# One RK4 kernel on one core: the addend of each closing written in halves, two sums of the third evaluation moved to ScalarE and GpSimd, and one semaphore for each closing

## The chip, the core and the metric

The kernel runs on one core of a Trainium2 chip. The metric is the device time of one execution in microseconds (us). A core has TensorE (PE), whose weight loads are shown apart (PEld), VectorE (DVE), ScalarE (ACT), GpSimd (POOL) and SyncE (SP). Each engine works through its own instructions in order, and the engines wait for one another through semaphores.

## What is computed

A FitzHugh-Nagumo network of 512 units is integrated with RK4 over 256 time steps for a batch of 16 rows, and the result is added to the input. Cut to what matters:

```python
def _derivative(q, p, drive, coupling, bias):
    i_couple = jnp.tanh(q) @ coupling.T
    dq = q - q ** 3 / 3.0 - p + drive + i_couple + bias
    dp = EPSILON * (q + ALPHA - BETA * p)
    return (dq, dp)

def _rk4_step(q, p, drive, coupling, bias):
    dq1, dp1 = _derivative(q, p, drive, coupling, bias)
    dq2, dp2 = _derivative(q + 0.5 * DT * dq1, p + 0.5 * DT * dp1, drive, coupling, bias)
    dq3, dp3 = _derivative(q + 0.5 * DT * dq2, p + 0.5 * DT * dp2, drive, coupling, bias)
    dq4, dp4 = _derivative(q + DT * dq3, p + DT * dp3, drive, coupling, bias)
    q_next = q + DT / 6.0 * (dq1 + 2 * dq2 + 2 * dq3 + dq4)
    p_next = p + DT / 6.0 * (dp1 + 2 * dp2 + 2 * dp3 + dp4)
    return (jnp.clip(q_next, -CLAMP, CLAMP), jnp.clip(p_next, -CLAMP, CLAMP))

(_, _), q_trace_tbn = jax.lax.scan(scan_fn, (cond, cond), drive_tbn)   # 256 steps
x = x + jnp.swapaxes(q_trace_tbn, 0, 1)                                # x: (16, 256, 512)
```

Each step needs the one before it, and within a step each of the four derivatives needs the one before it.

## The kernel before

The 512 units lie as 4 blocks of 128 on the partitions, the 16 batch rows beside them, so one state is a tile of 128 partitions by 4 x 16 = 64 values. Its two halves (h = 0 and 1) are two blocks each, 128x32. The 256 steps are unrolled; nothing is scheduled by a planner, and the order of each engine is the order of the code. A step has four evaluations, called stages here, k = 0 to 3.

In a stage the tanh is taken at more than fp16 precision: `t_hi` is the tanh of a rough state in fp16, `t_lo` the rest of the full tanh. TensorE multiplies a split weight matrix by them: 16 `small` matmuls (`w_lo` times `t_hi`) as soon as `t_hi` is there, and then 16 `large` ones (`w_hi` times both parts). The sums of half 0 and half 1 lie in banks of their own, `g_ps`.

One stage goes round this loop:

1. VectorE closes the stage: `close_large` for half 0 and half 1 (`rough` = coupling sum times a constant + `pre`), then `close_small` for both halves (`q_ps`, in the last stage `q_raw`, adds the low part).
2. ScalarE (`tanhs`) takes `t_hi` of each half of `rough`, and the full tanh `tf_ps` of each half of `q_ps`.
3. VectorE (`split_tanh`) writes `t_lo` of each half; two instructions each, the second reads an accumulator.
4. TensorE's `large` matmuls for half 0 and then half 1 follow; each half raises `coupled[h]` at its end.

Beside this loop ScalarE squares `q_ps` (`sq`), VectorE forms the cubic term (`cubic`, written to `a_ps`, which the profile calls `tf_ps` after its bank) and then `prepare`: `pre` = `a_ps` times a constant + a base of the stage. `pre` is what the closing adds, so a closing needs both `pre` and the matmuls. The bases and the second variable (`r0`, `r_new`) are sums made up on GpSimd (`add`), of parts that ScalarE scales (`scaled`). Two of the sums are made on VectorE in stage k = 2: `v2`, needed for the next `r_new`, and `base3`, the base of stage 3. In stage 3 VectorE also forms `r_new`, and stage 0 opens with `clip_q`, which writes the step's result to `q_all`, and with `first_base`.

The profile leaves buffer numbers out: `v` is v2, `base` any of base0 to base3, `base_up` base0_up, `q_v` q1_v, `q_x` q2_x, `e` any of e0, e2, e3. The two banks of half 0 alternate between `g_ps` and `g_ps_odd` from stage to stage.

Of the kernel before, what the change touches and what calls it, by code (L numbers as in the profile page):

```python
# [8 lines left out]
ALU = mybir.AluOpType  # L9
# [6 lines left out]
H = 0.5 * DT  # L16
# [48 lines left out]
def build(nc, x, cond, coupling, bias, out):  # L65
    B, T, N = x.shape
# [13 lines left out]
    with ctx:  # L80
# [9 lines left out]
        def sems(name):  # L90
            return [sem(f"{name}{h}") for h in range(2)]
# [32 lines left out]
        r0 = sb("r0", [P, J, B])[:, :, :]  # L124
        r_new = sb("r_new", [P, J, B])[:, :, :]
        names = ("m_r", "e_r", "y_r", "m_q", "y_q", "e0", "e2", "base0", "base0_up", "lz", "base1", "b2", "base2", "e3", "eq",
                 "yi", "rz", "rv", "q1_m", "q1_v", "q1_c", "v2", "z", "base3")
        t = {name: sb(name, [P, J, B])[:, :, :] for name in names}

        g_banks = [[ps("g_ps0"), ps("g_ps0_odd")], [ps("g_ps1")]]  # L130
# [21 lines left out]
        y_turned, y_ready = sem("y_turned"), sem("y_ready")  # L152

        rough_ready, q_ready, th_ready, tf_ready = sems("rough_ready"), sems("q_ready"), sems("th_ready"), sems("tf_ready")
        tl_ready, a_ready, pre_ready, coupled = sems("tl_ready"), sem("a_ready"), sem("pre_ready"), sems("coupled")
        sq_ready = sem("sq_ready")
        q_clipped, r_clipped = sem("q_clipped"), sem("r_clipped")
        m_r_ready, e_r_ready, y_r_ready = sem("m_r_ready"), sem("e_r_ready"), sem("y_r_ready")
# [3 lines left out]
        e0_ready, e2_ready, lz_ready, b2_ready, e3_ready = (sem(f"{n}_ready") for n in ("e0", "e2", "lz", "b2", "e3"))  # L162
        base_ready = [sem(f"base{k}_ready") for k in range(K)]
        yi_ready, rz_ready, rv_ready, rn_ready = sem("yi_ready"), sem("rz_ready"), sem("rv_ready"), sem("rn_ready")
        v2_ready = sem("v2_ready")

        def half(ap, h):
            return ap[:, h * HJ:(h + 1) * HJ, :]
# [35 lines left out]
        def _(pe):  # L204
# [45 lines left out]
            def couple(n):  # L250
                for kh in range(2):
                    pe.wait_ge(th_ready[kh], n + 1)
                    for jh in range(2):
                        if kh == 0 and jh == 1:
                            pe.wait_ge(q_ready[jh], n + 1)
                        for j in range(jh * HJ, (jh + 1) * HJ):
                            for k in range(kh * HJ, (kh + 1) * HJ):
                                small(n, j, k)
                for jh in range(2):
                    for kh in range(2):  # L260
                        if jh == 0:
                            pe.wait_ge(tl_ready[kh], n + 1)
                        for j in range(jh * HJ, (jh + 1) * HJ):
                            for k in range(kh * HJ, (kh + 1) * HJ):
                                last = large(n, j, k)
                    last.then_inc(coupled[jh], 1)

            for step in range(T):
                c, s = divmod(step, CH)
# [10 lines left out]
        def _(act):  # L280
# [31 lines left out]
            for step in range(T):  # L312
                c, s = divmod(step, CH)
                n = K * step
                tanhs(n, 0)
                if step > 0:
                    act.wait_ge(rn_ready, step)
                square(q_ps, q_raw)
                act.wait_ge(q_clipped, step + 1)
                scaled(t["m_q"], q0_of(step), -LAM * MU).then_inc(m_q_ready, 1)  # L320
                act.wait_ge(r_clipped, step + 1)
                scaled(t["m_r"], r0, -LAM).then_inc(m_r_ready, 1)
                scaled(t["e_r"], r0, TWICE_R2[0] - 1.0).then_inc(e_r_ready, 1)
                scaled(t["y_q"], q0_of(step), R_GAIN[1]).then_inc(y_q_ready, 1)
                scaled(t["y_r"], r0, R_GAIN[0]).then_inc(y_r_ready, 1)
                if s == 4 and c + 1 < NCH:
                    take_x(c + 1, 0)

                tanhs(n + 1, 1)
                square(sq, q_ps)  # L330
                act.wait_ge(a_ready, n + 2)
                scaled(t["q1_m"], q_ps, TWICE_R2[2]).then_inc(q1_m_ready, 1)
                scaled(t["q1_c"], q_ps, 1.0).then_inc(q1_c_ready, 1)
                if s == 4 and c + 1 < NCH:
                    take_x(c + 1, 1)

                tanhs(n + 2, 2)
                square(sq, q_ps)
                act.wait_ge(q1_c_ready, step + 1)
                scaled(t["q1_v"], t["q1_c"], R_GAIN[2]).then_inc(q1_v_ready, 1)  # L340
                act.wait_ge(eq_ready, step + 1)
                scaled(t["z"], t["eq"], THIRD).then_inc(z_ready, 1)
                if s == 4 and c + 1 < NCH:
                    take_x(c + 1, 2)

                tanhs(n + 3, 3)
                square(sq, q_ps)
                if s == 4 and c + 1 < NCH:
                    take_x(c + 1, 3)

        @block.gpsimd
        def _(pool):
# [11 lines left out]
            for step in range(T):  # L364
# [31 lines left out]
                if step + 1 < T:  # L396
                    pool.wait_ge(yi_ready, m)
                    add(t["rz"], r0, t["yi"], rz_ready)
                    pool.wait_ge(v2_ready, m)
                    pool.wait_ge(rz_ready, m)  # L400
                    add(t["rv"], t["rz"], t["v2"], rv_ready)
                    pool.wait_ge(rn_ready, m)
                    pool.tensor_scalar(r0, r_new, r_bounds[:, 0:1], r_bounds[:, 1:2], ALU.min,  # L403
                                       ALU.max).then_inc(r_clipped, 1)

        @block.vector
        def _(dve):
# [70 lines left out]
            def prepare(n, k, step):  # L478
                dve.wait_ge(a_ready, n + 1)
                on, ready = ((t["base0_up"], base0_up_ready), (t["base1"], base_ready[1]), (t["base2"], base_ready[2]),  # L480
                             (t["base3"], base_ready[3]))[k]
                dve.wait_ge(ready, step + 1)
                dve.scalar_tensor_tensor(pre, a_ps, LAST_CUBE if k == K - 1 else -H * G_TIMES[k] / 3.0, on, ALU.mult,  # L483
                                         ALU.add).then_inc(pre_ready, 1)

            def with_q(dst, by, addend, ready):
                dve.scalar_tensor_tensor(dst, q_ps, by, addend, ALU.mult, ALU.add).then_inc(ready, 1)  # L487

            def close_large(n, k, h):
                if h == 0:  # L490
                    dve.wait_ge(pre_ready, n + 1)
                dve.wait_ge(coupled[h], n + 1)
                dve.scalar_tensor_tensor(half(rough, h), g_ps(n, h)[:, :, 0, :], G_TIMES[k], half(pre, h),  # L493
                                         ALU.mult, ALU.add).then_inc(rough_ready[h], 1)

            def close_small(n, k, step, h):
                dve.wait_ge(rough_ready[h], n + 2)
                if k == 1 and h == 0:
                    dve.wait_ge(q1_c_ready, step + 1)
                dst = half(q_raw, h) if k == K - 1 else half(q_ps, h)  # L500
                dve.scalar_tensor_tensor(dst, g_ps(n, h)[:, :, 1, :], G_TIMES[k] / LO, half(rough, h), ALU.mult,  # L501
                                         ALU.add).then_inc(q_ready[h], 1)
# [10 lines left out]
            for step in range(T):  # L513
                c, s = divmod(step, CH)
                for k in range(K):
# [9 lines left out]
                    if k == 0:  # L525
                        first_base(step)
                    cubic(n, k, step)
                    if k == 2 and step + 1 < T:
                        dve.wait_ge(q1_v_ready, step + 1)
                        with_q(t["v2"], R_GAIN[3], t["q1_v"], v2_ready)  # L530
                    if k == 3 and step + 1 < T:
                        dve.wait_ge(rv_ready, step + 1)
                        with_q(r_new, R_GAIN[4], t["rv"], rn_ready)
                    prepare(n, k, step)
                    if k == 2:
                        dve.wait_ge(z_ready, step + 1)
                        with_q(t["base3"], Q2_SHARE, t["z"], base_ready[3])
                    close_large(n, k, 0)
                    close_large(n, k, 1)
                    close_small(n, k, step, 0)  # L540
# [27 lines left out]
```

## Time and profile before

| | |
|---|---|
| three runs | 1607.34, 1608.37, 1608.40 us (median 1608.37) |
| the profiled execution, its own time | 1607.27 us |
| its span, first to last instruction | 1605.2 us (2.1 us lie around it) |
| VectorE busy | 1421.0 us, 89% |
| TensorE matmuls busy | 1197.8 us, 75% |
| ScalarE busy | 1099.9 us, 69% |
| GpSimd busy | 1025.1 us, 64% |
| TensorE's granted clock | 1.0 of full speed throughout |

All engines work in each other's gaps, so the shares say little: what counts is which wait ends last in each stage. In the rows below a time of start is in us from the start of the span. An instruction's time runs to the end of its write, and the next one on the same engine can begin before that; where two equal ones follow each other they are merged as x2, and the time given is that of both together.

### The profile page before, as it was taken

The page shows a single profiled execution, that of the slowest core. Times are in us where ns is not written, and L with a number is a line of the kernel's source. Part 1 is how long each engine was busy: PE and PEld are TensorE (multiplying, and loading weights), DVE is VectorE, ACT ScalarE, POOL GpSimd, SP SyncE. Part 2 cuts the span into 40 slices and gives each one's busy share as a digit, 9 for nine tenths or more (in the row PEclk, how much of TensorE's full clock was granted, in tenths as well). Part 3 has the DMA queues.
Part 4 walks back from the last instruction along what each step waited for, and adds up shares of the span by engine and source line. Part 5 has one row for each costly group of instructions (what it writes and reads, how often), then busy time and mean ns, then how long its engine had stood idle before and what let it go on. Part 6 is the DMA issues. An engine that isn't in the chain of part 4 may idle for free.

```text
span 1605.2 us, 93243 instructions
## 1 busy us (share of the span) xinstructions
PE 1197.8 (75%) x33045; PEld 1032.6 (64%) x33045; DVE 1421.0 (89%) x11685; ACT 1099.9 (69%) x7553; POOL 1025.1 (64%) x3331
## 2 busy tenths in 40 slices
PE   3777777777777777777777777777777777777776
PEld 3666666666666666666666666666666666666665
DVE  7888998888888989888888888888898988888987
ACT  3677667776667776676766676667777666767675
POOL 2666666666666666666666666666666666666664
DMA  1000000000000000000000000000000000000000
GB/s 48 4 17 17 17 9 12 17 17 17 17 4 17 17 17 17 9 12 17 17 17 17 4 17 17 17 17 5 16 17 17 17 17 4 17 17 17 10 5 15
DMA packets 9741, 23.82 MB, mean 15 GB/s; under 512 B 548, under 2 KB 552, under 8 KB 9272
## 3 DMA queue, kind: packets, MB, share of 16 engines
q1 hardware_dynamic: 9272, 17.86, 4.2%
q8 instruction: 258, 4.23, 1.1%
q14 instruction: 211, 1.73, 0.3%
HBM read 9.47 MB, written 8.39 MB: 11 GB/s over the span
## 4 chain that ended last, share of the span: by engine, by line
DVE 66%; ACT 22%; issue 11%; DMA 0%; PE 0%; DVEq 0%; POOL 0%
ACT t_hilo L302 15%; DVE rough L493 15%; DVE t_hilo L460 13%; DVE pre L483 12%; DVE tf_ps L475 5%; ACT tf_ps L305 4%; DVE q_all L455 4%; DVE r_new L487 3%; DVE q_raw L501 3%; DVE tf_ps L473 3%; DVE y_nat L510 2%; DVE t_lo_top L460 2%; DVE q_ps L501 2%; ACT hd L290 1%; ACT q_m L297 0%
## 5 line engine op out<-in xcount | busy, mean ns | idle before, releaser
L242 PE MATMUL g_ps<-t_hilo,w_lo 128*128 128x16 f16 x12288 | 550.3, 175 | 177.4 <-ACT t_hilo L302 162.1
L302 ACT ACTIVATE t_hilo<-rough 128x32 f16<-128x32 f32 x2048 | 374.8, 227 | 395.3 <-DVE rough L493 363.1
L242 PEld LDWEIGHTS g_ps<-t_hilo,w_lo 128*128 128x128 f16 x12288 | 449.7, 105 | 256.3 <-ACT t_hilo L302 249.1
L247 PE MATMUL g_ps<-t_hilo,w_hi 128*128 128x32 f16 x12288 | 505.6, 189 | 0.0
L247 PEld LDWEIGHTS g_ps<-t_hilo,w_hi 128*128 128x128 f16 x12288 | 409.3, 105 | 8.1
L242 PE MATMUL g_ps_odd<-t_hilo,w_lo 128*128 128x16 f16 x4096 | 251.8, 177 | 206.0 <-ACT t_hilo L302 199.1
L460 DVE CUSTOM_DVE_ANT_1 t_hilo<-tf_ps,t_hilo 128x32 f16<-128x32 f32 x2048 | 307.4, 188 | 99.6 <-ACT tf_ps L305 34.3
L242 PEld LDWEIGHTS g_ps_odd<-t_hilo,w_lo 128*128 128x128 f16 x4096 | 188.8, 106 | 282.7 <-ACT t_hilo L302 282.7
L403 POOL TENSOR_SCALAR r<-r_new,r_bounds 128x64 f32<-128x64 f32 x255 | 100.2, 393 | 301.8 <-DVE r_new L487 301.8
L493 DVE SCALAR_TENSOR_TENSOR rough<-g_ps,pre 128x32 f32<-128x32 f32 x1536 | 254.4, 188 | 11.7 <-issue 1.8
L305 ACT ACTIVATE tf_ps<-q_ps 128x32 f32<-128x32 f32 x1536 | 209.8, 180 | 1.0 <-DVE q_ps L501 0.8
L501 DVE SCALAR_TENSOR_TENSOR q_ps<-g_ps,rough 128x32 f32<-128x32 f32 x1280 | 208.6, 196 | 0.6 <-issue 0.4
L247 PE MATMUL g_ps_odd<-t_hilo,w_hi 128*128 128x32 f16 x4096 | 201.9, 190 | 0.2 <-DVE t_lo_top L460 0.2
L483 DVE SCALAR_TENSOR_TENSOR pre<-tf_ps,base 128x64 f32<-128x64 f32 x768 | 167.7, 218 | 9.3 <-DVE tf_ps L475 0.2
L475 DVE SCALAR_TENSOR_TENSOR tf_ps<-sq,q_ps 128x64 f32<-128x64 f32 x768 | 174.7, 228 | 0.0
L460 DVE DVE_READ_ACCUMULATOR2_ANT t_lo_top<- 128x1 f32 x2048 | 170.5, 83 | 0.0
L309 ACT ACTIVATE sq<-q_ps 128x64 f32<-128x64 f32 x768 | 167.8, 218 | 0.0
L362 POOL TENSOR_TENSOR rv<-rz,v 128x64 f32<-128x64 f32 x255 | 81.5, 319 | 113.2 <-DVE v L487 113.2
L247 PEld LDWEIGHTS g_ps_odd<-t_hilo,w_hi 128*128 128x128 f16 x4096 | 150.9, 106 | 0.3 <-DVE t_lo_top L460 0.3
L362 POOL TENSOR_TENSOR base<-q_all,e 128x64 f32<-128x64 f32 x255 | 99.8, 391 | 79.7 <-DVE q_all L455 79.7
L493 DVE SCALAR_TENSOR_TENSOR rough<-g_ps_odd,pre 128x32 f32<-128x32 f32 x512 | 98.2, 192 | 27.0 <-DVE pre L483 2.0
L297 ACT ACTIVATE q_m<-q_ps 128x64 f32<-128x64 f32 x256 | 57.4, 224 | 78.7 <-DVE tf_ps L475 78.7
(81 smaller groups left out, 2283.2 us busy)
## 6 DMA issues: line engine op xcount, KB each, us to landing
x_nat<-in_x SPq DMA_DIRECT2D x32, 256.0 KB
out<-y_nat SPq DMA_DIRECT2D x32, 256.0 KB
c_nat<-in_L_cond_coupling SPq DMA_DIRECT2D x1, 1024.0 KB, 5.4
cond_nat<-in_cond SPq DMA_DIRECT2D x1, 32.0 KB, 5.2
bias_nat<-in_L_cond_bias SPq DMA_DIRECT2D x1, 2.0 KB
```

The costliest lines, as they stand in the source:

```text
L242: return pe.matmul(g_ps(n, j // HJ)[:, j % HJ, 1, :], w_lo[:, k, j * P:(j + 1) * P], t_hilo[n % 2][:, k, 0, :], start=(j % HJ == 0 and k = ...
L247: return pe.matmul(g_ps(n, j // HJ)[:, j % HJ, :, :], w_hi[:, k, j * P:(j + 1) * P], t_hilo[n % 2][:, k, :, :], start=False, stop=(k == J ...
L302: act.activation(t_hi(n, h), half(rough, h), ACT.Tanh, scale=one_over_s).then_inc(th_ready[h], 1)
L305: act.activation(half(tf_ps, h), half(q_raw, h) if k == 0 else half(q_ps, h), ACT.Tanh, scale=one_over_s).then_inc(tf_ready[h], 1)
L309: act.activation(dst, src, ACT.Square, scale=one_over_s).then_inc(sq_ready, 1)
L362: pool.tensor_tensor(dst, a, b, ALU.add).then_inc(ready, 1)
L403: pool.tensor_scalar(r0, r_new, r_bounds[:, 0:1], r_bounds[:, 1:2], ALU.min, ALU.max).then_inc(r_clipped, 1)
L460: dve.tensor_tensor_reduce(t_lo(n, h), half(tf_ps, h), t_hi(n, h), LO, 0.0, ALU.subtract, ALU.max, t_lo_top[:, h:h + 1]).then_inc(tl_ready ...
L475: ins = dve.scalar_tensor_tensor(a_ps, sq, -LAST_EDGE if k == K - 1 else -3.0, q_ps, ALU.add, ALU.mult)
L483: dve.scalar_tensor_tensor(pre, a_ps, LAST_CUBE if k == K - 1 else -H * G_TIMES[k] / 3.0, on, ALU.mult, ALU.add).then_inc(pre_ready, 1)
L493: dve.scalar_tensor_tensor(half(rough, h), g_ps(n, h)[:, :, 0, :], G_TIMES[k], half(pre, h), ALU.mult, ALU.add).then_inc(rough_ready[h], 1)
L501: dve.scalar_tensor_tensor(dst, g_ps(n, h)[:, :, 1, :], G_TIMES[k] / LO, half(rough, h), ALU.mult, ALU.add).then_inc(q_ready[h], 1)
```

## The change

It has three parts.

- **`pre` in halves.** `prepare` writes `pre` as two VectorE instructions of 128x32 in place of one of 128x64.
- **Stage 2's sums.** `v2` and `base3` are no longer formed by VectorE. ScalarE scales `q_ps` twice (`q2_v`, `q2_x`) after its `z`, once the cubic of stage 2 is done (`a_ready`). GpSimd adds: `ru` = `rz` + `q1_v`, `rv` = `ru` + `q2_v`, `base3` = `z` + `q2_x`. `close_small` of half 0 in stage 2, which overwrites `q_ps`, now waits for `q2_x_ready`.
- **One semaphore per closing.** `close_large` waited for `pre_ready` and `coupled[0]` at half 0 and for `coupled[1]` at half 1. Now each half waits for `closable[h]` alone, which the half of `pre` and TensorE's half both raise by one.

```diff
@@ scalar, stage 2
                 act.wait_ge(eq_ready, step + 1)
                 scaled(t["z"], t["eq"], THIRD).then_inc(z_ready, 1)
+                act.wait_ge(a_ready, n + 3)
+                scaled(t["q2_v"], q_ps, R_GAIN[3]).then_inc(q2_v_ready, 1)
+                scaled(t["q2_x"], q_ps, Q2_SHARE).then_inc(q2_x_ready, 1)
@@ gpsimd
                     add(t["rz"], r0, t["yi"], rz_ready)
-                    pool.wait_ge(v2_ready, m)
+                    pool.wait_ge(q1_v_ready, m)
                     pool.wait_ge(rz_ready, m)
-                    add(t["rv"], t["rz"], t["v2"], rv_ready)
+                    add(t["ru"], t["rz"], t["q1_v"], ru_ready)
+                    pool.wait_ge(q2_v_ready, m)
+                    pool.wait_ge(ru_ready, m)
+                    add(t["rv"], t["ru"], t["q2_v"], rv_ready)
+                pool.wait_ge(q2_x_ready, m)
+                pool.wait_ge(z_ready, m)
+                add(t["base3"], t["z"], t["q2_x"], base_ready[3])
@@ tensor, couple
-                    last.then_inc(coupled[jh], 1)
+                    last.then_inc(closable[jh], 1)
@@ vector, prepare
-                dve.scalar_tensor_tensor(pre, a_ps, LAST_CUBE if k == K - 1 else -H * G_TIMES[k] / 3.0, on, ALU.mult,
-                                         ALU.add).then_inc(pre_ready, 1)
+                for h in range(2):
+                    dve.scalar_tensor_tensor(half(pre, h), half(a_ps, h), LAST_CUBE if k == K - 1 else -H * G_TIMES[k] / 3.0,
+                                             half(on, h), ALU.mult, ALU.add).then_inc(closable[h], 1)
@@ vector, close_large
-                if h == 0:
-                    dve.wait_ge(pre_ready, n + 1)
-                dve.wait_ge(coupled[h], n + 1)
+                dve.wait_ge(closable[h], 2 * (n + 1))
@@ vector, close_small
+                if k == 2 and h == 0:
+                    dve.wait_ge(q2_x_ready, step + 1)
@@ vector, the step
-                    if k == 2 and step + 1 < T:
-                        dve.wait_ge(q1_v_ready, step + 1)
-                        with_q(t["v2"], R_GAIN[3], t["q1_v"], v2_ready)
...
-                    if k == 2:
-                        dve.wait_ge(z_ready, step + 1)
-                        with_q(t["base3"], Q2_SHARE, t["z"], base_ready[3])
```

VectorE's order in stage 0 of a step, from the base of the stage to the closings, before:

```order
L466 SCALAR_TENSOR_TENSOR base_up<-q_all,e 128x64 [waits q_clipped,e0_ready]
L473 SCALAR_TENSOR_TENSOR tf_ps<-q_ps,q_all 128x4x16 [waits q_clipped,sq_ready]
L483 SCALAR_TENSOR_TENSOR pre<-tf_ps,base_up 128x64 [waits base0_up_ready,a_ready]
L493 SCALAR_TENSOR_TENSOR rough<-g_ps,pre 128x32 [waits coupled0,pre_ready]
L493 SCALAR_TENSOR_TENSOR rough<-g_ps,pre 128x32 [waits coupled1]
L501 SCALAR_TENSOR_TENSOR q_ps<-g_ps,rough 128x2x16 [waits rough_ready0]
```

The same place of VectorE in the changed kernel:

```order
L476 SCALAR_TENSOR_TENSOR base_up<-q_all,e 128x64 [waits q_clipped,e0_ready]
L483 SCALAR_TENSOR_TENSOR tf_ps<-q_ps,q_all 128x4x16 [waits q_clipped,sq_ready]
L494 SCALAR_TENSOR_TENSOR pre<-tf_ps,base_up 128x32 [waits base0_up_ready,a_ready]
L494 SCALAR_TENSOR_TENSOR pre<-tf_ps,base_up 128x32
L502 SCALAR_TENSOR_TENSOR rough<-g_ps,pre 128x32 [waits closable0]
L502 SCALAR_TENSOR_TENSOR rough<-g_ps,pre 128x32 [waits closable1]
L512 SCALAR_TENSOR_TENSOR q_ps<-g_ps,rough 128x2x16 [waits rough_ready0]
```

`pre` became two instructions, the second without a wait, and the first closing waits for one semaphore in place of two.

VectorE's order in stage 2, from the cubic (written to `tf_ps`) to the first `q_ps`, before:

```order
L475 SCALAR_TENSOR_TENSOR tf_ps<-sq,q_ps 128x4x16 [waits sq_ready]
L487 SCALAR_TENSOR_TENSOR v<-q_ps,q_v 128x64 [waits q1_v_ready]
L483 SCALAR_TENSOR_TENSOR pre<-tf_ps,base 128x64 [waits base2_ready,a_ready]
L487 SCALAR_TENSOR_TENSOR base<-q_ps,z 128x64 [waits z_ready]
L493 SCALAR_TENSOR_TENSOR rough<-g_ps,pre 128x32 [waits coupled0,pre_ready]
L493 SCALAR_TENSOR_TENSOR rough<-g_ps,pre 128x32 [waits coupled1]
L501 SCALAR_TENSOR_TENSOR q_ps<-g_ps,rough 128x2x16 [waits rough_ready0]
```

The same place in the changed kernel:

```order
L485 SCALAR_TENSOR_TENSOR tf_ps<-sq,q_ps 128x4x16 [waits sq_ready]
L494 SCALAR_TENSOR_TENSOR pre<-tf_ps,base 128x32 [waits base2_ready,a_ready]
L494 SCALAR_TENSOR_TENSOR pre<-tf_ps,base 128x32
L502 SCALAR_TENSOR_TENSOR rough<-g_ps,pre 128x32 [waits closable0]
L502 SCALAR_TENSOR_TENSOR rough<-g_ps,pre 128x32 [waits closable1]
L512 SCALAR_TENSOR_TENSOR q_ps<-g_ps,rough 128x2x16 [waits q2_x_ready,rough_ready0]
```

The two sums are gone from this stretch, and the first `q_ps` has a second wait.

ScalarE's order in stage 2 of the changed kernel, up to the first tanh of stage 3:

```order
L309 ACTIVATE sq<-q_ps 128x64
L297 ACTIVATE q_v<-q_c 128x64 [waits q1_c_ready]
L297 ACTIVATE z<-eq 128x64 [waits eq_ready]
L297 ACTIVATE q_v<-q_ps 128x64 [waits a_ready]
L297 ACTIVATE q_x<-q_ps 128x64
L302 ACTIVATE t_hilo<-rough 128x2x16 [waits rough_ready0]
```

Before, `t_hilo` followed `z`; the two between them are new. TensorE's order is unchanged.

## Rows read from the trace of the kernel before

**Rows 1.** The page's chain that ended last, by engine and by line.

```profile
DVE 66%; ACT 22%; issue 11%; DMA 0%; PE 0%; DVEq 0%; POOL 0%
ACT t_hilo L302 15%; DVE rough L493 15%; DVE t_hilo L460 13%; DVE pre L483 12%; DVE tf_ps L475 5%; ACT tf_ps L305 4%; DVE q_all L455 4%; DVE r_new L487 3%; DVE q_raw L501 3%; DVE tf_ps L473 3%; DVE y_nat L510 2%; DVE t_lo_top L460 2%; DVE q_ps L501 2%; ACT hd L290 1%; ACT q_m L297 0%
```

**Rows 2.** Timeline, stage 0 of one step: start, length, engine, line, instruction.

```profile
800.35 0.61 PE L247 MATMUL g_ps<-t_hilo,w_hi 128*128 128x32 f16 x16
...
800.45 0.23 DVE L473 SCALAR_TENSOR_TENSOR tf_ps<-q_ps,q_all 128x64 f32<-128x64 f32 x1
...
800.71 0.22 DVE L483 SCALAR_TENSOR_TENSOR pre<-tf_ps,base_up 128x64 f32<-128x64 f32 x1
...
800.97 0.29 DVE L493 SCALAR_TENSOR_TENSOR rough<-g_ps,pre 128x32 f32<-128x32 f32 x2
...
801.20 0.35 ACT L302 ACTIVATE t_hilo<-rough 128x32 f16<-128x32 f32 x2
```

**Rows 3.** Timeline, stage 1 of the same step.

```profile
801.78 0.19 DVE L460 CUSTOM_DVE_ANT_1 t_hilo<-tf_ps,t_hilo 128x32 f16<-128x32 f32 x1
...
802.15 0.22 DVE L483 SCALAR_TENSOR_TENSOR pre<-tf_ps,base 128x64 f32<-128x64 f32 x1
802.16 0.38 PE L247 MATMUL g_ps<-t_hilo,w_hi 128*128 128x32 f16 x8
...
802.42 0.19 DVE L493 SCALAR_TENSOR_TENSOR rough<-g_ps_odd,pre 128x32 f32<-128x32 f32 x1
...
802.57 0.19 DVE L493 SCALAR_TENSOR_TENSOR rough<-g_ps,pre 128x32 f32<-128x32 f32 x1
802.65 0.37 ACT L302 ACTIVATE t_hilo<-rough 128x32 f16<-128x32 f32 x2 [0.16 <-DVE rough L493]
802.68 0.19 DVE L501 SCALAR_TENSOR_TENSOR q_ps<-g_ps_odd,rough 128x32 f32<-128x32 f32 x1
```

**Rows 4.** Timeline, stage 2 of the same step.

```profile
803.26 0.18 DVE L460 CUSTOM_DVE_ANT_1 t_hilo<-tf_ps,t_hilo 128x32 f16<-128x32 f32 x1
...
803.37 0.23 DVE L475 SCALAR_TENSOR_TENSOR tf_ps<-sq,q_ps 128x64 f32<-128x64 f32 x1
803.37 0.26 ACT L297 ACTIVATE z<-eq 128x64 f32<-128x64 f32 x1
...
803.40 0.61 PE L247 MATMUL g_ps<-t_hilo,w_hi 128*128 128x32 f16 x16
...
...
803.82 0.32 POOL L362 TENSOR_TENSOR rv<-rz,v 128x64 f32<-128x64 f32 x1 [0.43 <-DVE v L487]
803.92 0.32 DVE L493 SCALAR_TENSOR_TENSOR rough<-g_ps,pre 128x32 f32<-128x32 f32 x2
...
804.16 0.32 DVE L501 SCALAR_TENSOR_TENSOR q_ps<-g_ps,rough 128x32 f32<-128x32 f32 x2
```

**Rows 5.** Timeline, stage 3 of the same step.

```profile
804.99 0.22 DVE L487 SCALAR_TENSOR_TENSOR r_new<-q_ps,rv 128x64 f32<-128x64 f32 x1
...
805.12 0.38 PE L247 MATMUL g_ps<-t_hilo,w_hi 128*128 128x32 f16 x8
...
805.53 0.19 DVE L493 SCALAR_TENSOR_TENSOR rough<-g_ps,pre 128x32 f32<-128x32 f32 x1
```

**Rows 6.** The tile `pre`: durations in ns (min/median/max), all executions.

```profile
L493 DVE SCALAR_TENSOR_TENSOR rough<-g_ps_odd,pre x512: 191/192/193, 29.0 to 1597.6; 128x32 f32<-128x32 f32 x171
L483 DVE SCALAR_TENSOR_TENSOR pre<-tf_ps,base_up x256: 223/224/226, 27.2 to 1592.9; 128x64 f32<-128x64 f32 x128
```

**Rows 7.** The tile `q_all`: its clips, first and last start in us.

```profile
L455 DVE SCALAR_TENSOR_TENSOR q_all<-q_raw,q_top,q_least x256: 283/285/286, 32.5 to 1598.1; 128x64 f32<-128x64 f32 x128
```

**Rows 8.** Timeline: two successive clips, and a stall in an earlier step.

```profile
278.45 0.23 DVE L473 SCALAR_TENSOR_TENSOR tf_ps<-q_ps,q_all 128x64 f32<-128x64 f32 x1 [0.21 <-issue]
...
799.89 0.28 DVE L455 SCALAR_TENSOR_TENSOR q_all<-q_raw,q_top,q_least 128x64 f32<-128x64 f32 x1
...
805.98 0.28 DVE L455 SCALAR_TENSOR_TENSOR q_all<-q_raw,q_top,q_least 128x64 f32<-128x64 f32 x1
```

More of the change, by code:

```diff
@@ L126, in build @@
         names = ("m_r", "e_r", "y_r", "m_q", "y_q", "e0", "e2", "base0", "base0_up", "lz", "base1", "b2", "base2", "e3", "eq",
-                 "yi", "rz", "rv", "q1_m", "q1_v", "q1_c", "v2", "z", "base3")
+                 "yi", "rz", "rv", "q1_m", "q1_v", "q1_c", "q2_v", "q2_x", "ru", "z", "base3")
         t = {name: sb(name, [P, J, B])[:, :, :] for name in names}
@@ L154, in build @@
         rough_ready, q_ready, th_ready, tf_ready = sems("rough_ready"), sems("q_ready"), sems("th_ready"), sems("tf_ready")
-        tl_ready, a_ready, pre_ready, coupled = sems("tl_ready"), sem("a_ready"), sem("pre_ready"), sems("coupled")
+        tl_ready, a_ready, closable = sems("tl_ready"), sem("a_ready"), sems("closable")
         sq_ready = sem("sq_ready")
@@ L164, in build @@
         yi_ready, rz_ready, rv_ready, rn_ready = sem("yi_ready"), sem("rz_ready"), sem("rv_ready"), sem("rn_ready")
-        v2_ready = sem("v2_ready")
+        ru_ready, q2_v_ready, q2_x_ready = sem("ru_ready"), sem("q2_v_ready"), sem("q2_x_ready")
         def half(ap, h):
@@ L398, in _ @@
                     add(t["rz"], r0, t["yi"], rz_ready)
-                    pool.wait_ge(v2_ready, m)
+                    pool.wait_ge(q1_v_ready, m)
                     pool.wait_ge(rz_ready, m)
-                    add(t["rv"], t["rz"], t["v2"], rv_ready)
+                    add(t["ru"], t["rz"], t["q1_v"], ru_ready)
[5 more added lines that the diff above has]
+                add(t["base3"], t["z"], t["q2_x"], base_ready[3])
+                if step + 1 < T:
                     pool.wait_ge(rn_ready, m)
```

## The prediction

> **What bounds the kernel now.** I read the page's chain first, then the timeline of one ordinary step, stage by stage, and last the durations by tile. The chain is almost all VectorE and ScalarE, and puts 15% on `rough`, 15% on `t_hilo` of ScalarE and 12% on `pre`, nothing on TensorE [rows 1]. It follows a release or the engine's own order one instruction at a time, so it cannot say by how much a parallel branch is shorter. For that the stages have to be laid side by side.
>
> A closing of half h needs TensorE's `large` matmuls of that half and `pre`. When does each half start, and what came just before?
>
> - Stage 1: TensorE's second half ends at 802.16 + 0.38 = 802.54 and half 1 starts at 802.57. `pre` ends at 802.37 and half 0 starts at 802.42 [rows 3]. Half 0 waits for `pre`, half 1 for TensorE.
> - Stage 2: TensorE ends at 803.40 + 0.61 = 804.01. Half 0 starts at 803.92, and as the pair takes 0.32 and one lasts about 0.19 [rows 6], half 1 starts near 804.05: behind TensorE again [rows 4].
> - Stage 3: TensorE ends at 805.12 + 0.38 = 805.50, half 1 starts at 805.53 [rows 5].
> - Stage 0: TensorE ends at 800.35 + 0.61 = 800.96. `pre` ends at 800.93, half 0 starts at 800.97, and the pair takes only 0.29, so half 1 starts near 801.07, some 0.08 after TensorE would have let it (800.96 + 0.03) [rows 2]. Here both halves wait for `pre`.
>
> Which half matters for the next stage? In stage 1 half 1 ends at 802.57 + 0.19 = 802.76, and the second tanh starts right behind it: the pair begins at 802.65 and takes 0.37, so with some 0.23 for one (from stage 0's pair: 0.35 for two) the second starts at 802.79 [rows 2, 3]. ScalarE is in order, so the full tanh, the split and `large` come behind that second tanh. And `large` is set by the split, not by when `small` began: the second split of stage 1 ends at 801.97 and TensorE's half 1 at 802.54, 0.57 later; in stage 2 it is 803.44 and 804.01, 0.57 again [rows 3, 4]. So in stages 1 to 3 the loop is: TensorE's half 1, closing of half 1, second tanh, full tanh, splits, `large`. `pre` and half 0 lie beside it. Only in stage 0 is `pre` on it.
>
> **The change part by part.**
>
> *Pre in halves, stage 0.* Now the cubic (ends 800.68) is followed by `pre` at 800.71, whole, 0.224 us, and half 0 starts 0.04 after its end [rows 2, 6]. No row shows a 32-wide `pre`, but `rough` is the same operation with the same kinds of tiles (one input in PSUM, one in SBUF), 32 wide: 0.192 us when it starts alone [rows 6]. The first half of `pre` then ends 0.032 sooner and so does the wait of half 0: 800.94 in place of 800.97. The second half of `pre` must not be in the way. Two 32-wide instructions start 0.11 apart (802.57 and 802.68) [rows 3]: second half at 800.82, ended at 801.01, so half 0 can be issued from 800.93 and half 1 from 801.05. Half 1 moves from about 801.08 to 801.05, again 0.03. TensorE would allow 800.99, so this is not capped. The tanh pair, the full tanh, the splits and stage 1's `large` all hang on these two and move by the same. Gain 0.032 x 256 stages = **8.2 us**. Bounds of the unseen price: nothing if a half of `pre` took as long as the whole, and 0.08, the point at which TensorE takes over, if it were free: 0 to 20 us. I take the nearest row, 0.032.
>
> *Pre in halves, stages 1 to 3.* Half 0 starts earlier (stage 1: `pre` half at 802.15, done 802.34, closing at 802.38 in place of 802.42), half 1 still waits for TensorE: second half of `pre` is done at 802.26 + 0.19 = 802.45, before 802.54. Cost 0, gain 0. What hides the extra instruction is that wait for TensorE, 0.09 us in stage 1; without it the extra start would cost 0.11 per stage.
>
> *Stage 2's sums off VectorE.* Two 64-wide instructions leave a stretch that ends in a wait for TensorE. `pre` can start at 803.37 + 0.23 + 0.03 = 803.63, its second half ends at 803.93, TensorE at 804.01 [rows 4]. The closing of half 1 gains at most the 0.01 between 804.04 and 804.05: 0 to 2.6 us, I take 0, which is inside the rows' rounding.
>
> *The same sums elsewhere.* ScalarE gets two 64-wide instructions. They wait for the cubic, 803.60, so start at about 803.64; with z's 0.26 for each and the second started 0.14 after the first, as the tanh pair's are (0.37 less 0.23), they are done by 804.04, and by 804.16 if they do not overlap at all [rows 3, 4]. Two things stand behind them. The tanh of half 0 needs ScalarE from 803.86 + 0.19 + 0.02 = 804.07 on; the second tanh, which counts, only from 804.26. And the first `q_ps` closing, at 804.16, now waits for `q2_x`. Both hold, with 0.12 us to spare, 0 without overlap. GpSimd gets two more adds of 0.32: `ru` needs nothing that VectorE or the new scalings make and takes the time in which GpSimd now waits for `v` (0.43 of idle time before `rv`) [rows 4]. `rv` and `base3` follow. Even if both began only behind `q2_x`, each 0.1 after the end of what it waits for, they would end at 804.46 and 804.88. `rv` is needed by `r_new` at 804.99, `base3` by stage 3's `pre` right behind that [rows 5]. Cost 0; if that cover went, whatever `base3` is late would stop stage 3's `pre`, closings and tanh one for one.
>
> *One semaphore per closing.* Half 0 starts 0.04 to 0.05 after `pre` ends though it has two waits [rows 2, 3], no more than half 1 needs behind TensorE with one wait (0.03). At most 0.01 to 0.02 in stages where half 0 does not count. 0.
>
> *Stalls.* The mean step is (1598.1 - 32.5) / 255 = 6.14 us, an ordinary one 805.98 - 799.89 = 6.09 [rows 7, 8]. The 0.05 between, 13 us in all, are now and then stalls of VectorE that no engine explains, such as the 0.21 of idle time put down to issue [rows 8]. Between cubic and second closing of stages 1 to 3 a stall is partly covered by the wait for TensorE, and that cover grows by about 0.05 (half `pre`, and in stage 2 two instructions fewer). If a third of the stalls fall there (15 of VectorE's 45 instructions of a step) and 0.05 of some 0.2 each is newly covered, that is 13 / 3 / 4 = **1.1 us**; bounds 0 to 3.
>
> Sum: 1607.3 (the profiled execution's own time, on which all of this is read) - 8.2 - 1.1 = **1598.0 us**. The median of three is 1.1 above that execution, the lowest run equal to it; I leave the forecast on the execution's own scale.
>
> **The rivals.**
>
> - *The chain is right: half 0 and `pre` set every stage.* Then stage 1 gains 0.04, stage 2 0.06 (803.92 to 803.86), stage 3 0.03, stage 0 0.03: 0.16 x 256 = 41 us, time 1566 us. For it: 27% of the chain on `rough` and `pre` [rows 1]. Against it: half 1 starts 0.03 behind TensorE in three stages, and 0.57 from split to TensorE's end whatever `small` did.
> - *It does nothing that can be measured.* A 32-wide `pre` in front of another lasts as long as a wide one, or half 1 waits for something else. 1605 to 1609 us.
> - *Slower: the second half of `pre` pushes the closings back.* In stage 0 half 0 can start at 800.71 plus two issue gaps. At 0.11 that is 800.93 and hidden; from 0.13 on it passes 800.97 and the change loses. If each half held VectorE for its whole 0.19, half 0 would start at 801.09 + 0.04, 0.16 later than now: 41 us, 1648 us. At a gap of 0.15 it would be 0.04: 10 us, 1618 us. Against it speak the 0.11 of 802.57 to 802.68 and the 0.10 within stage 0's pair (0.29 less 0.19) [rows 2, 3].
>   The rows show 32-wide instructions starting 0.11 apart. The Trainium skill, "VectorE: DVE Perf Modes", section on the TRN2 errata, says that each instruction pays a fixed latency, 120 cycles plus one per element from PSUM at 0.96 GHz, and that many small tiles pay it each time; by it, as an estimate, two halves take 0.317 us where one whole takes 0.192, 0.125 more per stage, 32 us over 256, which would speak against this change. The measured 0.11 from start to start decides here.
> - *Slower by ScalarE.* `q2_x` ends after 804.16 in some or all steps. By 0.1 in every step 26 us; by rows only a stall brings it there.
>
> **How the numbers follow.** Differences within 0.2%, 3.2 us, count as no change, which is about what a measurement of this kernel can tell. Chances: stage 0's 0.03, with or without the stalls, 0.70 (1593 to 1602); more than that, the chain's reading in whole or part, 0.08; no measurable change 0.13; slower 0.09 (second half 0.05, ScalarE or GpSimd 0.04). Faster by over 0.2%: 0.78. The range of the likeliest case alone is 1593 to 1602; with half of the cases of no change it holds 8 in 10 as 1592 to 1605.
>
> **What would show it.** Stage 0: `pre` halves of 0.19 starting 0.11 apart, half 0's closing 0.03 nearer to the cubic's start, half 1 0.11 behind it. Stages 1 to 3: half 1 still 0.03 behind TensorE's end, half 0 standing free before it. `q_x` ended before the first `q_ps` closing of stage 2, `base` (base3) well before stage 3's `pre`. An ordinary step of 6.06 us. I am wrong if the ordinary step is 6.09 or more, if stage 1 to 3 steps shrink too, or if the mean grows away from the ordinary step.

## The result, and the profile after

The changed kernel takes 1595.08 us (median of four, 1594.63 to 1595.10), the kernel before 1608.17 us (four runs, 1607.34 to 1608.40). The ratio is 0.9919, 95% interval 0.9903 to 0.9934: 13.1 us faster. The forecast was made on the scale of the profiled execution: 9.3 us off its 1607.3, to 1598.0 (range 1592 to 1605). On that scale the time went from 1607.27 to 1595.07 us, 12.2 less.

The page of the changed kernel: its span, and the chain that ended last.

```profile
span 1593.0 us, 94522 instructions
DVE 65%; ACT 26%; issue 8%; DMA 0%; PE 0%; POOL 0%; DVEq 0%
ACT t_hilo L302 16%; DVE pre L494 15%; DVE t_hilo L470 12%; DVE rough L502 11%; DVE tf_ps L485 5%; ACT tf_ps L305 4%; DVE q_all L465 4%; DVE r_new L498 3%; DVE tf_ps L483 3%; DVE q_raw L512 3%; DVE y_nat L521 2%; DVE q_ps L512 2%; DVE t_lo_top L470 2%; ACT hd L290 1%; ACT q_v L297 1%
```

The chain gives `pre` even more than before, 15% for 12% [rows 1]: it did not tell where the gain would be.

The timeline of the changed kernel, stage 0 of an ordinary step, which answers to [rows 2]:

```profile
788.13 0.29 DVE L465 SCALAR_TENSOR_TENSOR q_all<-q_raw,q_top,q_least 128x64 f32<-128x64 f32 x1
...
788.58 0.61 PE L247 MATMUL g_ps<-t_hilo,w_hi 128*128 128x32 f16 x16
...
788.69 0.23 DVE L483 SCALAR_TENSOR_TENSOR tf_ps<-q_ps,q_all 128x64 f32<-128x64 f32 x1
...
788.95 0.29 DVE L494 SCALAR_TENSOR_TENSOR pre<-tf_ps,base_up 128x32 f32<-128x32 f32 x2
...
789.17 0.29 DVE L502 SCALAR_TENSOR_TENSOR rough<-g_ps,pre 128x32 f32<-128x32 f32 x2
...
789.40 0.35 ACT L302 ACTIVATE t_hilo<-rough 128x32 f16<-128x32 f32 x2
```

From the cubic's start to the first closing it was 0.52 us and is now 0.48; to the first tanh 0.75, now 0.71. The two halves of `pre` last 0.29 together, and the closings follow 0.22 after the first of them.

Stage 1 of the same step, answering to [rows 3]:

```profile
789.98 0.19 DVE L470 CUSTOM_DVE_ANT_1 t_hilo<-tf_ps,t_hilo 128x32 f16<-128x32 f32 x1
...
790.35 0.29 DVE L494 SCALAR_TENSOR_TENSOR pre<-tf_ps,base 128x32 f32<-128x32 f32 x2
...
790.36 0.37 PE L247 MATMUL g_ps<-t_hilo,w_hi 128*128 128x32 f16 x8
...
790.58 0.19 DVE L502 SCALAR_TENSOR_TENSOR rough<-g_ps_odd,pre 128x32 f32<-128x32 f32 x1
...
790.77 0.19 DVE L502 SCALAR_TENSOR_TENSOR rough<-g_ps,pre 128x32 f32<-128x32 f32 x1
790.80 0.42 ACT L302 ACTIVATE t_hilo<-rough 128x32 f16<-128x32 f32 x2
```

Half 1 starts at 790.77, with TensorE's end at 790.73. Half 0 now starts 0.19 before it, where it was 0.15, and nothing comes of it: the tanh pair only gets longer (0.42 from 0.37), because its second waits for half 1 all the same.

Stages 2 and 3, answering to [rows 4, 5], and the next clip:

```profile
791.60 0.61 PE L247 MATMUL g_ps<-t_hilo,w_hi 128*128 128x32 f16 x16
...
791.84 0.22 ACT L297 ACTIVATE q_v<-q_ps 128x64 f32<-128x64 f32 x1
791.96 0.22 ACT L297 ACTIVATE q_x<-q_ps 128x64 f32<-128x64 f32 x1
792.06 0.38 DVE L502 SCALAR_TENSOR_TENSOR rough<-g_ps,pre 128x32 f32<-128x32 f32 x2
792.23 0.32 POOL L365 TENSOR_TENSOR rv<-ru,q_v 128x64 f32<-128x64 f32 x1
...
792.36 0.32 DVE L512 SCALAR_TENSOR_TENSOR q_ps<-g_ps,rough 128x32 f32<-128x32 f32 x2
792.50 0.32 POOL L365 TENSOR_TENSOR base<-z,q_x 128x64 f32<-128x64 f32 x1
...
793.20 0.22 DVE L498 SCALAR_TENSOR_TENSOR r_new<-q_ps,rv 128x64 f32<-128x64 f32 x1
...
793.32 0.37 PE L247 MATMUL g_ps<-t_hilo,w_hi 128*128 128x32 f16 x8
793.33 0.28 DVE L494 SCALAR_TENSOR_TENSOR pre<-tf_ps,base 128x32 f32<-128x32 f32 x2
...
793.73 0.19 DVE L502 SCALAR_TENSOR_TENSOR rough<-g_ps,pre 128x32 f32<-128x32 f32 x1
...
794.18 0.29 DVE L465 SCALAR_TENSOR_TENSOR q_all<-q_raw,q_top,q_least 128x64 f32<-128x64 f32 x1
```

`q_x` ends at 792.18, before the first `q_ps` closing at 792.36; `base` (base3) ends at 792.82, half a microsecond before stage 3's `pre`. From clip to clip the step is 6.05 us, before 6.09 [rows 8].

The clips of the changed kernel, answering to [rows 7]:

```profile
L465 DVE SCALAR_TENSOR_TENSOR q_all<-q_raw,q_top,q_least x256: 283/285/286, 32.5 to 1586.0; 128x64 f32<-128x64 f32 x128
```

The mean step is (1586.0 - 32.5) / 255 = 6.092 us, from 6.140. That is 0.048 less, 12.1 us in all, but the ordinary step gives only 0.033 of it, 8.4 us. The other 3.7 us are in the steps that are longer than an ordinary one. To have one measure for all kernels: I took the distances between clips from each trace, called the one at a fifth of their order the ordinary step, and summed what all 255 exceed it: the stalls.

### The profile page after: what moved, and what is told of

The parts are those of the page before. It is cut to its first block, busy times and chain, and to the rows that moved or that the text cites. A ratio compares the mean times of both kernels' runs of the same rounds, so it can differ in the third digit from the quotient of the medians.

```text
span 1593.0 us, 94522 instructions
## 1 busy us (share of the span) xinstructions
PE 1229.8 (77%) x33045; PEld 1066.5 (67%) x33045; DVE 1435.7 (90%) x12198; ACT 1214.9 (76%) x8065; POOL 1173.8 (74%) x3842
## 4 chain that ended last, share of the span: by engine, by line
DVE 65%; ACT 26%; issue 8%; DMA 0%; PE 0%; POOL 0%; DVEq 0%
ACT t_hilo L302 16%; DVE pre L494 15%; DVE t_hilo L470 12%; DVE rough L502 11%; DVE tf_ps L485 5%; ACT tf_ps L305 4%; DVE q_all L465 4%; DVE r_new L498 3%; DVE tf_ps L483 3%; DVE q_raw L512 3%; DVE y_nat L521 2%; DVE q_ps L512 2%; DVE t_lo_top L470 2%; ACT hd L290 1%; ACT q_v L297 1%
## 5 line engine op out<-in xcount | busy, mean ns | idle before, releaser
L242 PE MATMUL g_ps<-t_hilo,w_lo 128*128 128x16 f16 x12288 | 576.1, 176 | 152.1 <-ACT t_hilo L302 143.7
L242 PEld LDWEIGHTS g_ps<-t_hilo,w_lo 128*128 128x128 f16 x12288 | 473.5, 105 | 229.4 <-ACT t_hilo L302 224.6
L302 ACT ACTIVATE t_hilo<-rough 128x32 f16<-128x32 f32 x2048 | 409.3, 227 | 266.8 <-DVE rough L502 192.7
L242 PE MATMUL g_ps_odd<-t_hilo,w_lo 128*128 128x16 f16 x4096 | 260.1, 177 | 187.2 <-ACT t_hilo L302 183.3
L502 DVE SCALAR_TENSOR_TENSOR rough<-g_ps,pre 128x32 f32<-128x32 f32 x1536 | 269.2, 190 | 2.9 <-PE g_ps L247 0.6
L494 DVE SCALAR_TENSOR_TENSOR pre<-tf_ps,base 128x32 f32<-128x32 f32 x1536 | 220.0, 184 | 19.0 <-DVE tf_ps L485 0.4
L365 POOL TENSOR_TENSOR ru<-rz,q_v 128x64 f32<-128x64 f32 x255 | 81.4, 319 | 45.4 <-ACT q_v L297 44.1
L365 POOL TENSOR_TENSOR rv<-ru,q_v 128x64 f32<-128x64 f32 x255 | 81.1, 318 | 37.1 <-POOL ru L365 0.9
```

The costliest lines, as they stand in the source:

```text
L242: return pe.matmul(g_ps(n, j // HJ)[:, j % HJ, 1, :], w_lo[:, k, j * P:(j + 1) * P], t_hilo[n % 2][:, k, 0, :], start=(j % HJ == 0 and k = ...
L302: act.activation(t_hi(n, h), half(rough, h), ACT.Tanh, scale=one_over_s).then_inc(th_ready[h], 1)
L365: pool.tensor_tensor(dst, a, b, ALU.add).then_inc(ready, 1)
L494: dve.scalar_tensor_tensor(half(pre, h), half(a_ps, h), LAST_CUBE if k == K - 1 else -H * G_TIMES[k] / 3.0, half(on, h), ALU.mult, ALU.add ...
```

## Where the stalls are

In the kernel before, the longer steps are almost all those in which every 128th entry of VectorE's queue (the 64th, 192nd, ... of the trace) falls at certain places: 113 of the 255 steps hold such an entry, and 12.8 of the 13.4 us lie in them. Stand-alone waits count as entries: an instruction that waits for two semaphores keeps the one that the code names first, and the second is an entry of its own ahead of it. The places of a step with 56 entries in the kernel before, worked out from its trace, in order of time (place: what it is, and the us by which the step was longer when the 128th entry fell there; a dot: it never did; most places were hit once or twice, none more than three times, and the median is given):

```
 4:wait 0   5:t_lo_top 0   6:base_up .   7:wait 0.30   8:tf_ps 0.30   9:wait 0.14   10:pre 0.29
11:wait 0.13   12:rough 0.24   13:rough 0.16   14:q_ps 0.06   15:q_ps 0   16:t_hilo .   17 to 21: 0
22:pre 0.13   23:wait 0   24:rough 0.33   25:rough 0.25   26:wait .   27:q_ps 0.31   28:q_ps 0.24   29 to 35: 0   36:pre .
37:base 0.19   38:wait 0.16   39:rough .   40:rough 0.25   41:q_ps 0.17   42:q_ps 0.07   43 to 48: 0   49:r_new .
50:pre 0.12   51:wait 0   52:rough .   53:rough 0.26   54:q_raw 0.15   55:q_raw .   0 to 3: 0
```

The trace notes a wait when the queue handles it, so some stand one or two places ahead of their place in the code: the wait at 4 belongs to the `base_up` at 6, 19 to the `pre` at 22, 35 to 36 and 48 to 50. Read so, the costly places are the few entries right behind a stand-alone wait. Each closing of half 0 had such a wait in front (11, 23, 38, 51), and the change takes out all four.

## The experiments

Each experiment is compared with the kernel before in its own session, whose median was 1607.6 to 1608.1 us. The stalls are read from one profiled execution of each kernel.

| kernel | median us | ratio, 95% interval | ordinary step us | stalls us |
|---|---|---|---|---|
| before | 1608.2 | | 6.087 | 13.4 |
| the changed kernel | 1595.1 | 0.9919 (0.9903 to 0.9934) | 6.054 | 9.7 |
| halves_only | 1661.0 | 1.0330 (1.0316 to 1.0344) | 6.267 | 17.2 |
| semaphore_only | 1600.7 | 0.9956 (0.9942 to 0.9969) | 6.086 | 6.6 |
| sums_only | 1609.8 | 1.0010 (1.0001 to 1.0019) | 6.087 | 15.3 |
| after_56 | 1596.5 | 0.9929 (0.9915 to 0.9942) | 6.054 | 10.3 |
| in_step_idle | 1600.5 | 0.9957 (0.9944 to 0.9971) | 6.054 | 15.7 |
| in_step_exposed | 1602.0 | 0.9965 (0.9951 to 0.9978) | 6.054 | 16.6 |
| halves_and_semaphore | 1602.6 | 0.9970 (0.9958 to 0.9982) | 6.087 | 8.4 |
| halves_in_stage0 | 1593.2 | 0.9911 (0.9896 to 0.9926) | 6.054 | 7.9 |
| before_one_wait | 1596.8 | 0.9931 (0.9917 to 0.9945) | 6.087 | 3.1 |
| after_one_wait | 1589.4 | 0.9884 (0.9869 to 0.9899) | 6.054 | 4.1 |
| stage0_one_wait | 1589.0 | 0.9881 (0.9866 to 0.9896) | 6.054 | 4.0 |

### One part at a time

**halves_only** is the kernel before with

```diff
-                dve.scalar_tensor_tensor(pre, a_ps, ..., on, ALU.mult, ALU.add).then_inc(pre_ready, 1)
+                for h in range(2):
+                    dve.scalar_tensor_tensor(half(pre, h), half(a_ps, h), ..., half(on, h), ...).then_inc(pre_ready, 1)
...
-                if h == 0:
-                    dve.wait_ge(pre_ready, n + 1)
+                dve.wait_ge(pre_ready, 2 * n + 1 + h)
                 dve.wait_ge(coupled[h], n + 1)
```

> Only pre in halves; both closings wait for the half of pre and for TensorE, each by its own semaphore; stage 2's sums stay on VectorE. An ordinary step was 6.09 us before and 6.05 after. Theory 1 (stage 0 alone counts, 0.032 to 0.034 per step): the ordinary step falls to 6.05 to 6.06, with the whole of that gain; the total falls by 8.5 us give or take what the rare stalls of VectorE do (13 us before, 10 after). Theory 2 (the three parts each give a share): about a third, the ordinary step at 6.08. The second closing now has two waits, which may cost it up to 0.05 in each stage behind TensorE; if so the step is 6.09 or more, up to 0.2 longer.

It is 53 us slower. The timeline of halves_only, stage 1: TensorE's second half and the two closings.

```profile
776.67 0.38 PE L247 MATMUL g_ps<-t_hilo,w_hi 128*128 128x32 f16 x8
...
776.94 0.19 DVE L493 SCALAR_TENSOR_TENSOR rough<-g_ps_odd,pre 128x32 f32<-128x32 f32 x1
777.15 0.19 DVE L493 SCALAR_TENSOR_TENSOR rough<-g_ps,pre 128x32 f32<-128x32 f32 x1
```

TensorE ends at 777.05 and half 1 starts 0.10 later; with one wait it was 0.03 [rows 3]. The stand-alone wait for `coupled[1]` in front of it has to be served by the queue before the closing can be issued; the trace has it 0.065 us ahead of the closing. Some 0.07 in each of the three stages behind TensorE, less what stage 0 gains, make the 0.18 that the step grew. The expectation had named this cost as up to 0.05 per stage (it is 0.07), and an upper end of 0.2 for the step. So the halves do not pay with these two waits, and with one wait for each closing they do. One rival was not run: the two waits of half 1 in the other order, so that `coupled[1]` stays with the closing and the stand-alone wait is the one for `pre`, which ends earlier.

**semaphore_only** leaves `pre` whole; it raises `closable[0]`, and TensorE raises both:

```diff
-                                         ALU.add).then_inc(pre_ready, 1)
+                                         ALU.add).then_inc(closable[0], 1)
...
-                if h == 0:
-                    dve.wait_ge(pre_ready, n + 1)
-                dve.wait_ge(coupled[h], n + 1)
+                dve.wait_ge(closable[h], (2 - h) * (n + 1))
```

> Only the semaphore: pre whole, it raises the first half's semaphore alone, the closings have one wait each. Theory 1: the ordinary step stays at 6.09, since the first closing waits for pre in stage 0 anyway and does not count in stages 1 to 3, where it starts some 0.02 earlier. Theory 2: 0.02 to 0.05 in each of two stages, 10 us and more. The stalls may move the total by 3 us either way, as a step has 52 instructions of VectorE's queue in place of 56.

The ordinary step stays, as theory 1 has it, and yet the kernel is 7.2 us faster, all of it in the stalls (13.4 to 6.6), twice what the expectation allowed for them. Its clips, for the mean step of 6.112:

```profile
L455 DVE SCALAR_TENSOR_TENSOR q_all<-q_raw,q_top,q_least x256: 284/285/288, 32.9 to 1591.4; 128x64 f32<-128x64 f32 x128
```

**sums_only** is the changed kernel with whole `pre`, `pre_ready` and `coupled` as before.

> Only stage 2's sums on ScalarE and GpSimd. Theory 1: the ordinary step stays at 6.09 (at most 0.01 less, stage 2's pair of closings), the first closing of stage 2 starts 0.03 to 0.04 earlier and then waits beside TensorE. Theory 2: 0.06 per step, 15 us. The queue has 55 instructions per step, as in the changed kernel: if the stalls lost 3.7 us by where they fall and not by more cover, the total falls by about that here too.

The ordinary step stays and the total is 1.8 us longer, with 1.9 us more stalls. The guess that 55 entries per step would by themselves bring fewer stalls fell: this kernel has them too. The move brings one stand-alone wait more, for `q2_x`.

**halves_and_semaphore** is the kernel before with both of the first two edits, the sums left on VectorE.

> The changed kernel with stage 2's two sums still on VectorE: pre in halves and one semaphore per closing. Stage 0's gain of 0.034 needs both (with halves and two waits each, the step grew to 6.28). Theory 1: stage 0 as in the changed kernel, stages 1 and 3 too. In stage 2 VectorE has v, two halves of pre and base3 before the closings: 0.11 more than before with nothing to spare there, so the first closing starts near 0.05 to 0.1 later than before and the second moves from TensorE's end by 0.05 to 0.1: ordinary step 6.10 to 6.16, total 1605 to 1620. So the sums' move, worth nothing alone, would be what makes the halves pay. Theory 2 (the sums' move is worth nothing): 6.05, total near 1596.

The timeline of stage 2 in it: TensorE, the sum for base3 and the closings.

```profile
800.83 0.61 PE L247 MATMUL g_ps<-t_hilo,w_hi 128*128 128x32 f16 x16
...
801.28 0.21 DVE L488 SCALAR_TENSOR_TENSOR base<-q_ps,z 128x64 f32<-128x64 f32 x1
...
801.41 0.28 DVE L492 SCALAR_TENSOR_TENSOR rough<-g_ps,pre 128x32 f32<-128x32 f32 x2
```

TensorE ends at 801.44. The closings stand 0.10 apart, so half 1 starts near 801.51, 0.07 behind TensorE: VectorE is the bound here now. Stage 2 loses the 0.033 that stage 0 gains and the ordinary step is 6.087, a little under the 6.10 to 6.16 expected. So the sums' move, nothing by itself, is worth 1602.6 - 1595.1 = 7.5 us once `pre` is in halves.

**halves_in_stage0** is the changed kernel with `pre` whole in stages 1 to 3.

> The changed kernel with pre in halves in stage 0 alone; in stages 1 to 3 pre is whole and raises the first closing's semaphore. Theory 1 (only stage 0 counts): ordinary step 6.05, as in the changed kernel, the first closing of stages 1 to 3 up to 0.04 later without effect. With 52 entries per step and three fewer in the part of the step where a stall costs, the total is equal or 1 to 3 us less. Theory 2 (the first half matters in every stage): 0.03 to 0.04 in each of three stages lost, 20 us and more above the changed kernel.

The ordinary step is that of the changed kernel to the nanosecond. The first half's closing counts in stage 0 alone; the chain's reading (0.16 per step) is out. With three entries fewer the stalls are 1.8 us less, and so is the total.

### What the stalls follow

**after_56** adds one satisfied wait in front of stage 2's splits.

> The changed kernel with one more wait, on a semaphore raised long ago, in the idle time before stage 2's splits: 56 entries in VectorE's queue per step, as before, in place of 55. The work of a step is the same. The stalls sit at every 128th entry of the queue in both traces and cost nothing to 0.35 us by where in the step they fall. Theory A (the change gave more cover behind TensorE): the stalls stay near 10 us, the total within 1 us of the changed kernel. Theory B (other places were hit): the ordinary step stays 6.05 and the stalls go back towards 13 us, the total 2 to 4 us above the changed kernel.

1.4 us above the changed kernel, with 0.6 us more stalls: between what A and B expected. Neither the number of entries nor the place they shift to explains 3.7 us.

**in_step_idle** and **in_step_exposed** add waits on semaphores raised long ago, behind the wait for `tf_ready` in `split_tanh`:

```diff
                 dve.wait_ge(tf_ready[h], n + 1)
+                for extra in range(idle_waits(n, h)):
+                    dve.wait_ge(*done_long_ago[extra])
```

> The changed kernel with waits on semaphores raised long ago added to VectorE's queue, all in the idle time before the splits of stages 1 to 3, so that every step has exactly 64 entries (55 in the changed kernel). Every 128th entry of the queue, where the traces show the stalls, then falls at one and the same entry of every second step: here among the added waits before stage 1's splits, where the traces showed no cost. If the place in the step decides what a stall costs: the ordinary step stays 6.05 us, nearly no step is longer, the total is 7 to 9 us below the changed kernel, near 1587. If the stalls come from something else (time, DMA, the other engines): 10 us of them stay, and nine more entries per step mean more of them: 1595 or above.

> The same kernel as the one before it, with ten more waits once, in the first step alone: they shift the 128th entry to the wait in front of stage 0's cubic in every second step, where a stall cost 0.33 us in the changed kernel's trace. If the place decides: 127 stalls of 0.33 us, 42 us above the kernel with the idle place, near 1629. If not: the same time within 1 us.

The set-up of these two did not come out: on the chip two of the added waits often share an entry, a step had 61 entries in place of 64, and the 128th fell everywhere in turn. So a fixed place was not tried: 1600.5 us agrees with the second alternative of in_step_idle (1595 or above) without deciding it, and the 42 us between the two kernels did not come. But both have the changed kernel's ordinary step and 6.0 and 6.9 us more stalls, and the table by place shows where. In in_step_idle, the places behind the added waits, which cost nothing in halves_and_semaphore (16 to 21 there):

```
16:wait 0.03   17:wait 0.23   18:t_hilo 0.22   19:t_lo_top 0.23   20:t_hilo 0.19   21:wait 0.15   22:t_lo_top 0.10   23:tf_ps 0
```

The same again in front of stages 2 and 3: 0.16 to 0.39 from the added waits to the last split, at places that were free. A stand-alone wait, even a satisfied one in idle time, makes the next few places costly.

That gave theory C, and its test. In **before_one_wait** nothing is changed but waits. The base of a stage and its cubic raise one semaphore, `prepared[k]`; `q1_c` raises `closable[1]`; the cubic's wait for `q_clipped` goes, since `first_base` ahead of it has waited for the same. ScalarE and GpSimd wait for what the merged semaphores stood for by `prepared` and `rough_ready[1]`. One stand-alone wait of eleven per step is left:

```diff
-                dve.wait_ge(a_ready, n + 1)
-                dve.wait_ge(ready, step + 1)
+                dve.wait_ge(prepared[k], 2 * (step + 1))
...
-                dve.wait_ge(coupled[h], n + 1)
+                dve.wait_ge(closable[h], 2 * (n + 1) if h == 0 else n + 1 + step + (k >= 1))
...
-                if k == 1 and h == 0:
-                    dve.wait_ge(q1_c_ready, step + 1)
```

> The kernel before with nothing changed but semaphores: wherever a VectorE instruction waited for two of them, the two are merged into one that both raisers raise, or a wait that another stands for is left out. A second wait of an instruction is an entry of its own in the queue (`wait` in the trace); of eleven per step one stays, in front of first_base. pre is whole and stage 2's sums are on VectorE. Theory C: the stalls at every 128th entry are covered while the queue runs ahead of VectorE, and show only when the 128th entry is one of the next few behind a stand-alone wait (places right behind one cost 0.13 to 0.33 us in all traces, others nearly nothing). Then the stalls fall from 13.4 us to 1 to 3, the ordinary step stays 6.09, the total falls by 10 to 12 us, to near 1597. Theory D (stalls follow the number of entries or chance): 46 entries in place of 56, so stalls fall to 11 us, total 1605.

1596.8 us, where C said near 1597 and D 1605; stalls 3.1 us from 13.4, the ordinary step unchanged. Of the places only 6 and 7, behind the one wait left (0.33 and 0.23), and 25 and 36 cost anything. What ended VectorE's idle times points the same way, though these lines hold only a part of the stalls (4.5 of 13.4 us). The waits of the kernel before, idle time of VectorE that no engine explains (us in total, times, longest):

```profile
DVE rough L493 <- issue: 1.8, 9, 0.2
DVE tf_ps L473 <- issue: 1.2, 6, 0.2
DVE q_ps L501 <- issue: 1.0, 5, 0.2
DVE base_up L466 <- issue: 0.5, 2, 0.2
```

And of before_one_wait, where one of them is left:

```profile
DVE base_up L466 <- issue: 0.7, 3, 0.2
```

**after_one_wait** and **stage0_one_wait** are the same merging on the changed kernel and on halves_in_stage0, with `q2_x` raising `closable[1]` too.

> The same merging on the changed kernel: 48 entries per step in place of 55, one stand-alone wait in place of eight. Ordinary step 6.05 as in the changed kernel. Theory C: stalls from 9.7 to 1 to 3 us, total 7 to 9 us less than the changed kernel, near 1587. Theory D: 8.5 us of stalls stay, total near 1594.

> The merging on the changed kernel with pre in halves in stage 0 alone (1593.2 us as measured). Ordinary step 6.05. Theory C: near 1587 too, within 1 us of the kernel before it in this list. Theory D: 1592.

1589.4 and 1589.0 us, both with the ordinary step of 6.054. C's direction holds; its 1587 was 2 us too low for both, since 4 us of stalls stay. D said 1594 and 1592, so the second of the two lies between C and D, nearer to C. These two beat both kernels: 19 us, 1.2%, below the kernel before. Which of the two is the better one these runs do not tell apart.

## Why the prediction came out as it did

The time lay in the range, and the sign was right. The larger term was right by its mechanism. The other 3.7 us, for which 1.1 stood in the sum, came from the waits, a term put at 0. Step by step:

- **Stage 0 alone counts.** Right, and to size: 0.032 was taken, the ordinary step fell by 0.033. halves_in_stage0 shows that the other stages add nothing. The two halves of `pre` start 0.29 - 0.19 = 0.10 apart, the 0.11 of the rows. By the Trainium skill, "VectorE: DVE Perf Modes", section on the TRN2 errata, as an estimate, two halves would take 0.125 more than one whole; they take 0.29 where it was 0.224, 0.07 more, and in stage 0 none of it is in the closings' way.
- **The sums' move costs nothing and brings nothing.** Right alone (sums_only). Not said: that with halves on VectorE's queue there would be no room for them in stage 2. The prediction reckoned the halves with the sums gone and never priced the one without the other; 7.5 us hang on it.
- **One semaphore per closing: 0.** This is the step that failed. It was read in an ordinary step, at half 0 alone. There it costs the step nothing, though the 0.05 of stage 1 already held some of a second wait's price, which the prediction took for nothing: in semaphore_only half 0 starts 0.018 earlier there. It missed two things. With the halves as halves_only writes them, half 1, the closing that does count, has a second wait too: 53 us with it. And a stand-alone wait exposes the stalls behind it: alone, the merging is worth 7.2 us.
- **Stalls: 1.1 us.** Mis-sized; 3.7. The mechanism given, more cover behind TensorE, is not what the runs show. From kernel to kernel the stalls go 13.4, 6.6 (semaphore_only), 8.4 (with the halves), 9.7 (with the sums moved): 6.8 us less by the four stand-alone waits at the closings, 1.7 more with the halves and 1.4 more with the sums, whose `q2_x` brings a stand-alone wait (1.9 more in sums_only). Why the halves bring more was not tried.
- **ScalarE and GpSimd in time.** Right: `q_x` ended 0.18 ahead of its closing (0.12 forecast) and base3 half a microsecond ahead of `pre`.

## What to carry to other kernels

Where a chain hops between engines every 0.2 us, find for each pair of halves which one the next stage really waits for, by its distance to the releaser (here 0.03 us), not by the chain's shares; a part that does not count can be made earlier for nothing. Let an instruction wait for one semaphore: have all that it needs raise the same one with a count, or leave out a wait that an earlier one on the engine stands for. Such a count is safe only where no raiser can come round a second time before the others have raised it; here the next stage's matmuls hang on this stage's closings. And read a mean step beside an ordinary one: the difference is a cost of its own, with causes of its own.

## What was not expected of the hardware

- VectorE's queue stalls at every 128th entry, and where it shows, a step is 0.1 to 0.4 us longer. Nearly all of it is hidden unless one of the few entries ahead is a stand-alone wait. With eleven such waits a step it came to 13.4 us, with one to 3.1.
- The Trainium skill, "Advanced Engine Details and Errata", section "Engine Queue Depths", gives VectorE a queue of 8 entries. The reach seen here is shorter: in before_one_wait the two entries behind the one wait cost 0.33 and 0.23 and the third nothing, and in in_step_idle the cost is gone six entries behind the last added wait. That the queue running ahead is what hides a stall is argued from this, not measured by itself.
- The Trainium skill, "Runtime: NRT & Kernel Launch", section "Instruction fetch mechanics", has instructions fetched in blocks of 256 while the block before runs. The stalls here come every 128 entries, so the measurement differs in the size. The trace has instruction packets of 8.2 KB (1.73 MB in 211), and with VectorE's queue at 93 blocks of 128 entries in place of 113 there are 20 fewer of them. So instructions come in blocks of the size at which the stalls recur; that a fetch is what stalls was not shown by a run.
- A second wait costs 0.07 us when the stand-alone one ends last, as at half 1 in halves_only. It costs nothing when that one ended long ago: half 0 of stage 0 starts 1.078 us after the clip in the kernel before and in semaphore_only. What the places 25 and 36 of before_one_wait stall on (0.12 and 0.28 us, with no wait near) stays open.

The line of the DMA queue for those packets (number, MB, share), first in the kernel before, then in before_one_wait:

```profile
q14 instruction: 211, 1.73, 0.3%
q14 instruction: 191, 1.56, 0.3%
```
